# Rounding the last block's weights by magnitude, with signs split off on ScalarE

## What was changed

ScalarE writes the sign of each piece into a ring of four tiles and its absolute value over the piece (`split`); VectorE then takes block maxima of the absolute values, masks the exponent of the 16 maxima, forms the magic number and subtracts the piece from it; GpSimd makes one subtraction, into the output tile; VectorE clips the upper side and multiplies by the sign. VectorE and GpSimd now share one magic tile, so `scaled` of a piece waits until GpSimd is through with the one before, and the clip of that one stands between its limits and its magic number. The output ring has five tiles instead of six, and the next load into a raw tile waits for VectorE instead of GpSimd. ScalarE's program gets 34 splits among its other work.

```diff
@@ -70,7 +70,8 @@
 EXPO = 0x7F800000
 BOTH = 2 * HF
 MX_RING = 4
-MX_OUT_RING = 6
+MX_OUT_RING = 5
+SIGN_RING = 4
 
 H0, WN = 8, D // P
 MASK_BIG = -float(2 ** 31)
@@ -87,6 +88,7 @@
...
@@ -1149,15 +1151,16 @@
 
     PIECES = 2 * MT + KT * len(DOWN_PARTS)
 
-    def __init__(self, chip, region, nf4):
+    def __init__(self, chip, region, nf4, gap):
         self.chip, sem, take = chip, chip.sem, region.take
         self.raw = [take(D) for _ in range(MX_RING)]
+        nb = D // MXB
+        self.am = [gap.take(nb) for _ in range(2)]
+        self.mlow = [gap.take(nb) for _ in range(2)]
+        self.lim = [gap.take(nb, BF16) for _ in range(2)]
+        self.magic, self.less = take(D), take(D)
         self.out = [take(D, BF16) for _ in range(MX_OUT_RING)]
-        nb = D // MXB
-        self.am = [take(nb) for _ in range(2)]
-        self.mlow = [take(nb) for _ in range(2)]
-        self.lim, self.nlim = ([take(nb, BF16) for _ in range(2)] for _ in range(2))
-        self.ex = [take(D) for _ in range(2)]
+        self.sign = [gap.take(D, BF16)] + [take(D, BF16) for _ in range(SIGN_RING - 1)]
         self.wgu = take(KT * BOTH, BF16).rearrange("p (k h) -> p k h", k=KT)
         self.wd = take(MT * D, BF16).rearrange("p (m d) -> p m d", m=MT)
 
@@ -1165,7 +1168,8 @@
         self.s_wl = own + nf4.s_wl[0:MX_RING - 3]
         self.landed_before = [0] * 3 + [16 * PER_CHUNK * len(range(u, CHUNKS, RAW_RING)) for u in range(MX_RING - 3)]
         self.s_sc = sem("mxw_scale_step")
-        self.s_sub = sem("mxw_round_step")
+        self.s_sub = sem("mxw_rounded")
+        self.s_sign = sem("mxw_signs_ready")
         self.s_clip = sem("mxw_clip_step")
         self.s_t = sem("mxw_transposed")
         self.s_w = sem("mxw_stored")
@@ -1183,44 +1187,80 @@
     def loaded(self, sp, p):
         src, r, c = self.piece(p)
         if p >= MX_RING:
-            sp.wait_ge(self.s_sub, 2 * (p - MX_RING + 1))
+            sp.wait_ge(self.s_sc, 6 * (p - MX_RING + 1))
         sp.dma_start(self.raw[p % MX_RING][0:r, 0:c], src).then_inc(self.s_wl[p % MX_RING], 16)
 
-    def limits(self, p):
+    def landed(self, engine, p):
+        engine.wait_ge(self.s_wl[p % MX_RING], self.landed_before[p % MX_RING] + 16 * (p // MX_RING + 1))
+
+    def split(self, act, pieces):
+
+        for p in pieces:
+            _, r, c = self.piece(p)
+            raw = self.raw[p % MX_RING][0:r, 0:c]
+            self.landed(act, p)
+            if p >= SIGN_RING:
+                act.wait_ge(self.s_clip, 2 * (p - SIGN_RING + 1))
+            self.chip.nc.scalar.activation(self.sign[p % SIGN_RING][0:r, 0:c], raw, ACT.Sign).then_inc(self.s_sign, 1)
+            act.wait_ge(self.s_sign, 2 * p + 1)
+            self.chip.nc.scalar.activation(raw, raw, ACT.Abs).then_inc(self.s_sign, 1)
+
+    def block_limits(self, dve, p):
+
+        nc, at = self.chip.nc, 6 * p
         _, r, c = self.piece(p)
-        return [t[p % 2][0:r, 0:c // MXB] for t in (self.am, self.mlow, self.lim, self.nlim)]
+        am, mlow, lim = (t[p % 2][0:r, 0:c // MXB] for t in (self.am, self.mlow, self.lim))
+        dve.wait_ge(self.s_sign, 2 * p + 2)
+        nc.vector.tensor_reduce(am, by_block(self.raw[p % MX_RING][0:r, 0:c]), AX.X, ALU.max)\
+            .then_inc(self.s_sc, 1)
+        dve.wait_ge(self.s_sc, at + 1)
+        nc.vector.tensor_scalar(am.bitcast(U32), am.bitcast(U32), EXPO, None, ALU.bitwise_and).then_inc(self.s_sc, 1)
+        dve.wait_ge(self.s_sc, at + 2)
+        nc.vector.tensor_scalar(mlow, am, 0.25 * 1.5 * 2.0 ** 22, None, ALU.mult).then_inc(self.s_sc, 1)
+        nc.vector.tensor_scalar(lim, am, 1.5, None, ALU.mult).then_inc(self.s_sc, 1)
 
     def scaled(self, dve, p):
+
+        nc, at = self.chip.nc, 6 * p
         _, r, c = self.piece(p)
-        dve.wait_ge(self.s_wl[p % MX_RING], self.landed_before[p % MX_RING] + 16 * (p // MX_RING + 1))
-        if p >= 2:
-            dve.wait_ge(self.s_sub, 2 * (p - 1))
-        mx_magic(self.chip.nc, dve, self.s_sc, 6 * p, self.raw[p % MX_RING][0:r, 0:c], self.ex[p % 2][0:r, 0:c],
-                 *self.limits(p), 1)
+        src, magic, less = (t[0:r, 0:c] for t in (self.raw[p % MX_RING], self.magic, self.less))
+        dve.wait_ge(self.s_sc, at + 3)
+        if p:
+            dve.wait_ge(self.s_sub, p)
+        nc.vector.scalar_tensor_tensor(out=by_element(magic), in0=by_element(src), scalar=2.0 ** 22,
+                                       in1=per_element(self.mlow[p % 2][0:r, 0:c // MXB]), op0=ALU.mult, op1=ALU.max)\
+            .then_inc(self.s_sc, 1)
+        dve.wait_ge(self.s_sc, at + 5)
+        nc.vector.tensor_tensor(less, magic, src, ALU.subtract).then_inc(self.s_sc, 1)
 
     def rounded(self, pool, p):
+
+        _, r, c = self.piece(p)
+        pool.wait_ge(self.s_sc, 6 * p + 6)
+        if p >= MX_OUT_RING:
+            pool.wait_ge(self.s_t, p - MX_OUT_RING + 1)
+        self.chip.nc.gpsimd.tensor_tensor(self.out[p % MX_OUT_RING][0:r, 0:c], self.magic[0:r, 0:c], self.less[0:r, 0:c],
+                                          ALU.subtract).then_inc(self.s_sub, 1)
+
+    def clipped(self, dve, p):
+
         nc = self.chip.nc
         _, r, c = self.piece(p)
-        src, ex = self.raw[p % MX_RING][0:r, 0:c], self.ex[p % 2][0:r, 0:c]
-        pool.wait_ge(self.s_sc, 6 * p + 6)
-        nc.gpsimd.tensor_tensor(src, src, ex, ALU.add).then_inc(self.s_sub, 1)
-        pool.wait_ge(self.s_sub, 2 * p + 1)
-        if p >= MX_OUT_RING:
-            pool.wait_ge(self.s_t, p - MX_OUT_RING + 1)
-        nc.gpsimd.tensor_tensor(self.out[p % MX_OUT_RING][0:r, 0:c], src, ex, ALU.subtract).then_inc(self.s_sub, 1)
-
-    def clipped(self, dve, p):
-        _, r, c = self.piece(p)
-        dve.wait_ge(self.s_sub, 2 * p + 2)
+        out, sign = self.out[p % MX_OUT_RING][0:r, 0:c], self.sign[p % SIGN_RING][0:r, 0:c]
+        dve.wait_ge(self.s_sub, p + 1)
         dve.wait_ge(self.s_sc, 6 * p + 6)
-        mx_clipped(self.chip.nc, dve, self.s_clip, 2 * p, self.out[p % MX_OUT_RING][0:r, 0:c], *self.limits(p)[2:])
+        nc.vector.tensor_tensor(by_element(out), by_element(out), per_element(self.lim[p % 2][0:r, 0:c // MXB]), ALU.min)\
+            .then_inc(self.s_clip, 1)
+        dve.wait_ge(self.s_clip, 2 * p + 1)
+        nc.vector.tensor_tensor(out, out, sign, ALU.mult).then_inc(self.s_clip, 1)
 
     def steps(self, dve, pieces):
 
         for p in pieces:
-            self.scaled(dve, p)
+            self.block_limits(dve, p)
             if p:
                 self.clipped(dve, p - 1)
+            self.scaled(dve, p)
 
     def transposes(self, pe, pieces):
         for p in pieces:
...
@@ -2297,48 +2343,73 @@
                     if c == 2:
                         h_t_stored(chip, act, 2, 0)
                 nf4.silus(act, nf4.tiles_of(CHUNKS - 2))
+                act.wait_ge(nf4.s_used, LEVELS * CHUNKS)
+                mxw.split(act, range(0, 3))
                 for n in nf4.tiles_of(CHUNKS - 1):
                     nf4.stored(act, n)
                 nf4.silus(act, nf4.tiles_of(CHUNKS - 1))
+                mxw.split(act, range(3, 4))
                 mxw.stores(act, range(0, 2))
+                mxw.split(act, range(4, 5))
 
                 act.wait_ge(chip.s_x, 2)
                 a2.query_loads(act)
                 a1.query_exponentials(act)
                 a1.outputs_copied(act)
+                mxw.split(act, range(5, 6))
                 a2.keys_stored(act, 0)
+                mxw.split(act, range(6, 7))
                 f1.scalar(act)
+                mxw.split(act, range(7, 8))
                 mxw.stores(act, range(2, 3))
                 a2.values_stored(act, 0)
+                mxw.split(act, range(8, 9))
                 mxw.stores(act, range(3, 5))
+                mxw.split(act, range(9, 11))
 
                 h_t_stored(chip, act, 6, 2)
                 a2.keys_stored(act, 1)
+                mxw.split(act, range(11, 12))
                 mxw.stores(act, range(5, 6))
                 for r in range(KV2):
                     a2.queries_stored(act, r)
+                    mxw.split(act, range(12 + r, 13 + r))
                     mxw.stores(act, (range(6, 7), range(7, 9), range(9, 11), range(11, 13))[r])
                 a2.values_stored(act, 1)
+                mxw.split(act, range(16, 17))
                 mxw.stores(act, range(13, 14))
                 for n in range(2 * KV2):
                     a2.exponential(act, n)
+                    if n in (1, 3, 5):
+                        mxw.split(act, range(17 + n // 2, 18 + n // 2))
                     if n in (2, 4, 6):
                         mxw.stores(act, range(13 + n // 2, 14 + n // 2))
                 a3.queries_weighted(act)
-                mxw.stores(act, range(17, 22))
+                for p in range(20, 24):
+                    mxw.split(act, range(p, p + 1))
+                    mxw.stores(act, range(p - 3, p - 2))
+                mxw.stores(act, range(21, 22))
+                mxw.split(act, range(24, 25))
```

(24 more changed lines are left out.)

## What the kernel has to compute

```python
def _quant_elem(x, mbits):
    emin = 0.0
    max_norm = (2.0 - 2.0 ** (-mbits)) * 2.0 ** EMAX      # EMAX = 2
    ax = jnp.abs(x)
    e = jnp.floor(jnp.log2(jnp.maximum(ax, 2.0 ** (-30))))
    e = jnp.maximum(e, emin)
    step = jnp.exp2(e - mbits)
    q = jnp.round(x / step) * step
    return jnp.clip(q, -max_norm, max_norm)

def _mx_quant(x, mbits):
    xb = x.reshape(s[:-1] + (s[-1] // BLOCK, BLOCK))      # BLOCK = 32
    amax = jnp.max(jnp.abs(xb), axis=-1, keepdims=True)
    shared_exp = jnp.floor(jnp.log2(jnp.where(amax > 0, amax, 1.0))) - EMAX
    scale = jnp.exp2(shared_exp)
    q = _quant_elem(xb / scale, mbits) * scale
    ...

def _mx_linear(x, w):
    return jnp.matmul(_mx_quant(x, 3), _mx_quant(w, 1).T)

gate = _mx_linear(x, w_gate)       # w_gate, w_up: 1376 x 512
up = _mx_linear(x, w_up)
return _mx_linear(jax.nn.silu(gate) * up, w_down)      # w_down: 512 x 1376
```

## Where the time went without the edit

| | |
|---|---|
| three runs, median (lowest, highest) | 454.33 us (452.95, 454.79) |
| profiled execution, slowest core | span 459.3 us |
| spans of the eight cores | 448.4 to 459.3 us |
| TensorE matmuls, busy | 382.7 us (83%) |
| VectorE, busy | 399.5 us (87%) |
| ScalarE, busy | 205.5 us (45%) |
| GpSimd, busy | 109.4 us (24%) |
| chain that ended last | PE 40%, DVE 33%, ACT 12%, issue 10% |

### Profiler output for the unedited kernel

How to read it: one execution, slowest core, us unless ns; L and a number is a source line. 1 busy time by engine, 2 the same in 40 slices (tenths; PEclk the granted TensorE clock), 3 DMA queues, 4 the chain that set the end, 5 groups by cost and what they waited for, 6 DMA issues and landing times.

```text
span 459.3 us, 7551 instructions; the slowest of 8 cores (448.4 to 459.3 us)
## 1 busy us (share of the span) xinstructions
PE 382.7 (83%) x2821; PEld 247.8 (54%) x2821; DVE 399.5 (87%) x655; ACT 205.5 (45%) x656; POOL 109.4 (24%) x110
## 2 busy tenths in 40 slices
PE   3689889798898999998887792849966998958997
PEld 3435435355564566656675492723423768626865
DVE  4699989999997899898388999999999779998592
ACT  3266785979998998941210121204401111220210
POOL 2500000100000000004224544435525336243040
PEclk9757999989998999999798997959998788876888
DMA  5600932022102100205433762243111104100000
GB/s 114 231 17 13 311 108 71 0 70 69 37 34 69 44 15 1 69 1 206 133 166 121 208 210 60 80 151 131 41 39 46 46 2 100 33 16 1 1 1 23
DMA packets 15814, 35.51 MB, mean 77 GB/s; under 512 B 3105, under 2 KB 5025, under 8 KB 14882
## 3 DMA queue, kind: packets, MB, share of 16 engines
q1 hardware_dynamic: 15634, 31.89, 22.4%
q10 hardware_dynamic: 144, 3.15, 1.9%
HBM read 33.65 MB, written 0.26 MB: 74 GB/s over the span
## 4 chain that ended last, share of the span: by engine, by line
PE 40%; DVE 33%; ACT 12%; issue 10%; DMA 2%; POOL 2%; SPq 1%; DVEq 0%; ACTq 0%; POOLq 0%
PE bank L353 16%; PE bank L209 8%; DVE region_nf L1097 6%; DVE region_nf L1095 6%; ACT region_nf L394 5%; DVE region_nf L1103 4%; DVE region_nf L1110 4%; ACT region_nf L305 3%; PE bank L443 3%; DVE region_nf L341 2%; DMA region_scratch<-in_mask 2%; PE bank L494 2%; PE bank L418 1%; DVE region_scratch L1454 1%; ACT region_nf L487 1%
## 5 line engine op out<-in xcount | busy, mean ns | idle before, releaser
L341 DVE TENSOR_SCALAR region_nf<-region_nf 128x1536 f16<-128x1536 f32 x157 | 138.8, 952 | 7.3 <-ACT region_nf L305 5.8
L353 PE MATMUL bank<-region_nf 128*128 128x512 f16 x495 | 128.4, 400 | 9.2 <-ACT region_nf L394 6.6
L1206 POOL TENSOR_TENSOR region_nf<-region_nf 128x512 f32<-128x512 f32 (+2 forms) x34 | 45.3, 1332 | 226.6 <-DVE region_nf L1103 226.6
L353 PEld LDWEIGHTS bank<-region_nf 128*128 128x128 f16 x495 | 47.5, 101 | 65.9 <-issue 13.7
L209 PE MATMUL bank<-ones,ident 128*128 128x128 bf16 x962 | 74.0, 246 | 1.9 <-POOL nf_shift L260 1.9
L209 PEld LDWEIGHTS bank<-ones,ident 128*128 128x128 bf16 x962 | 69.2, 113 | 7.1 <-issue 2.9
L305 ACT ACTIVATE region_nf<-region_nf,nf_rec 128x64 f32<-128x64 f32 x240 | 60.8, 405 | 7.6 <-DVE nf_rec L292 7.6
L1110 DVE TENSOR_TENSOR region_nf<-region_nf 128x512 bf16<-128x512 bf16 (+2 forms) x68 | 58.1, 854 | 2.0 <-POOL region_nf L1210 0.8
L394 ACT ACTIVATE region_nf<-bank,nf_absmax_scaled 128x64 f32<-128x64 f32 x238 | 49.6, 392 | 12.2 <-PE bank L353 7.7
L1210 POOL TENSOR_TENSOR region_nf<-region_nf 128x512 bf16<-128x512 f32 (+2 forms) x34 | 43.7, 1285 | 2.7
L1255 ACT COPY region_nf<-bank 128x512 bf16<-128x512 bf16 (+1 forms) x22 | 12.7, 575 | 59.1 <-PE bank L1244 59.1
(11 more groups left out here) (273 smaller groups left out, 513.7 us busy)
## 6 DMA issues: line engine op xcount, KB each, us to landing
region_nf<-in_l_w SPq DMA_DIRECT2D x30, 256.0 KB, 3.7
region_nf<-in_l_wq ACTq DMA_DIRECT2D x1, 3072.0 KB, 11.8
region_nf<-in_l_wo SPq DMA_DIRECT2D x4, 768.0 KB, 5.2
region_nf<-in_l_w_gate SPq DMA_DIRECT2D x10, 256.0 KB, 2.7
region_nf<-in_l_w_up SPq DMA_DIRECT2D x10, 256.0 KB, 2.9
region_nf<-in_l_w_down SPq DMA_DIRECT2D x8, 256.0 KB, 2.9
region_l<-in_l_worg SPq DMA_DIRECT2D x1, 1024.0 KB, 9.7
region_l<-in_l_down SPq DMA_DIRECT2D x1, 1024.0 KB, 12.6
```

What stands on the lines that cost most here:

```text
L341: self.chip.nc.vector.tensor_scalar(side, self.raw[c % RAW_RING], BOUNDS[i], step, ALU.is_le if i < ZERO else ALU.is_gt, ALU.mult).then_in ...
L353: mm = self.chip.nc.tensor.matmul(self.chip.bank(5 + j), self.fold[:, i, :], self.sides[at % SIDE_RING][:, j * D:(j + 1) * D], start=(i == ...
L1206: nc.gpsimd.tensor_tensor(src, src, ex, ALU.add).then_inc(self.s_sub, 1)
```

## A guess before measuring

The prediction took VectorE to set the pace from about 200 us on. 20 us from 22 pieces, less 2 for the start, 1 unexplained and 6 for TensorE and stalls, gave about 11 us less: 443 us, between 434 and 453.

## Timing with the edit

The edit saved 4.6% of the run time.

The changed kernel takes 433.01 us (median of 4 runs, 432.82 to 434.81) against 454.31 us, a ratio of 0.9542 (95% interval 0.9518 to 0.9565): 21.3 us less. Profiled, its slowest core has a span of 431.1 us (cores 421.5 to 431.1) where that of before had 459.3 us. The slowest cores of the two profiles differ by more than the median times do: the slowest core of before had a mean granted TensorE clock of 0.883 of full speed and those of after 0.937.

The account below looks back on a forecast made before the run.

Parts of the forecast that it names:

- the saving per piece: VectorE's work on each weight piece: about 4.3 us instead of 5.18 us, so 0.9 us less per piece.
- the pair of clip and sign: VectorE's upper clip and sign multiplication per piece: from 0.87 towards 0.58 us each, 1.2 us together in the sum.
- The waiting for GpSimd: VectorE's remaining wait for GpSimd in each piece, estimated at 0.4 us.
- 1 us for which no reason was given: A term of 1 us taken off the 20 us gain in the net sum, without explanation.
- How many pieces keep it: Of the 34 weight pieces, 22 were taken to keep the 0.9 us saving: 20 us.
- the 7 us set aside: Taken off the gain: 6 us for TensorE's work, its fillers and stalls behind ScalarE, and 1 us unexplained.
- The last attention: Three pieces at 397 to 413 us give nothing back net, waiting until ScalarE has split piece 29.
- The start: Piece 0's split waits for the level matmuls: about 4 us lost, some 2 given back by pieces 1 and 2.
- Stalls: In the attentions, TensorE's own work or fillers ending last, with stalls behind ScalarE, lose 6 us of the gain.
- The way to a slower kernel: ScalarE's in-order splits hold up VectorE and attentions by 1 us or more per piece: 462 us; slower, chance 0.12.

## Afterwards

### Why the prediction had the right direction and too small a size

I forecast 443 us, 434 to 453, and the kernel took 433.0. That it would be faster, that VectorE sets the pace in most of the time from about 200 us on, and that less GpSimd beside it would shorten its passes, was right. The gain was put at 11 us and is 21.3.

**Main cause of the outcome.** VectorE waits for GpSimd less. Of the old kernel's 5.18 us per piece, 2.02 us was VectorE passes held up until the GpSimd pass beside them ended: with GpSimd's passes cut to 16 columns from the seventh piece on, and VectorE's instructions as they were, a piece took 3.16 us and the kernel 416.6 us (ratio 0.9114). In the changed kernel a piece takes 3.78 us with about 0.24 us of such waiting. One idle GpSimd pass per piece added to the changed kernel, whose result nobody needs, took the ratio to the kernel before from 0.9542 back to 0.9824 (448.1 us). The buffers, the loads and ScalarE's share are those of the changed kernel in that run and those of the old kernel in the other, so they don't carry the gain. Nor does TensorE's granted clock, which rose in the third attention from 0.89 to 0.98 or 1.00: VectorE waited there for only 2.7 of 95.7 us before. The new sequence is not less work for VectorE: without the waiting it is 0.4 us a piece dearer than the old one. Two things help. One pass remains of two: the old kernel without GpSimd's first pass took 4.10 us a piece, of which 0.9 is still waiting. And the pass that remains starts 0.16 us behind the block maximum, whose duration is 1.02 us beside a GpSimd pass and without one; that leaves 0.24 us of waiting.

The Trainium skill, "SBUF — State Buffer", section "Who interferes with whom", says that GpSimd's SBUF ports are VectorE's second pair, that the loser of that pair "fully blocks" until the other's instruction is over, and that a reduction on this chip never contends. The traces agree: held passes over 512 columns end 0.28 us after the GpSimd pass does, those over 16 elements 0.03 us after it, and the maximum keeps its 1.02 us.

**The step that failed: the saving per piece.** I put a piece at about 4.3 us, 0.9 us below the old one; it is 3.78, 1.4 us below. The term that was mis-sized is the pair of clip and sign, at 0.58 us each. I took that for the price of such a pass with GpSimd out of the way, from the mean of six clips in the last feed-forward part. But GpSimd works in that part too, and the mean was mixed: five took 0.42 us and one 1.37 us, held itself by a GpSimd pass that ends at 444.82 us, 0.28 us before it:

```profile
443.28 1.82 DVE L1110 TENSOR_TENSOR region_scratch<-region_scratch 128x512 bf16<-128x512 bf16 x2
443.44 1.38 POOL L1134 TENSOR_TENSOR region_scratch<-region_scratch 128x512 f32<-128x512 f32 x1 [0.96 <-DVE region_scratch L1103]
```

The free price is 0.42 us, and the two passes take 0.80 us together from start to start, not 1.2. The waiting for GpSimd was put at 0.4 us and is 0.24.

With 1.4 us in place of 0.9 for the same 22 pieces, and the other terms as they stood, the sum would have been about 22 us. That this is so near 21.3 is in part luck, as the next paragraphs show. The sum also held 1 us for which no reason was given; no run shows it.

**How many pieces keep it.** I let 22 pieces count. The third attention, with 16, gave 20.0 us of the 22 that 16 times 1.4 would be. The feed-forward part before it, with 5, gave 3.5, the one behind it, with 2, gave 2.0. With 1.8 from the last attention the pieces gave 27.3 us, where 22 times 1.4, less the 7 us set aside, is 24.

**The last attention.** I expected three pieces to give nothing net there, because VectorE would wait until ScalarE had split piece 29. The wait is there, 3.0 us, and VectorE's stretch from the end of the score maxima to the attention's division, four pieces, took 18.9 us before and 17.8 after. The wait stands in the first line here, beside one for TensorE, from VectorE's waits after (columns: us in total, times, longest; its total of 11.9 us also has the wait for piece 0, 7.7 us, told below):

```profile
DVE region_scratch L1214 <- ACT region_nf L1206: 11.9, 3, 7.7
...
DVE neg_max L1861 <- PE bank L1788: 2.3, 1, 2.3
```

With three splits ahead of the exponentials VectorE waited for splits for 8.8 us in all instead of 11.9, and the stage fell from 50.0 to 46.9 us. The stage's eight pieces together gave 1.8 us, so the loss was wider than I had it. A further part lies ahead of the score maxima: VectorE is through with its first three pieces sooner and waits 2.3 us for the scores, which TensorE starts only after its row of 50 small matmuls that nobody reads (4.6 us, 359.83 to 364.41 us). The maxima begin 16.9 us into the stage before and 17.0 after. No run took those matmuls away, so that they are what holds the scores up is read from the order alone.

**The start.** I reckoned 2 us lost, net. The end of the first feed-forward part moved from 219.1 to 222.4 us, but the first 77 us, in which the programs are the same, differ by some us from core to core. From the first attention's update to the end of that part it is 142.2 us before and 146.3 after, and 144.1 in the kernel with the early splits, whose program is the same up to there. So the start cost 2 to 4 us. VectorE stood 7.7 us until ScalarE had split piece 0:

```profile
206.71 2.84 PE L445 MATMUL bank<-h_tr,region_nf 128*128 128x128 f32 x24
...
208.69 0.28 ACT L454 ACTIVATE region_nf<-bank 128x128 f32<-128x128 f32 x1 [5.08 <-PE bank L445]
208.87 0.62 ACT L1204 ACTIVATE region_scratch<-region_nf 128x512 bf16<-128x512 f32 x1
209.52 0.63 ACT L1206 ACTIVATE region_nf<-region_nf 128x512 f32<-128x512 f32 x1
...
210.26 1.01 DVE L1214 TENSOR_REDUCE region_scratch<-region_nf 128x16 f32<-128x512 f32 x1 [7.71 <-ACT region_nf L1206]
```

I had the split begin with the end of the level matmuls; it came later still, at 208.87 us, behind an activation that waited for a result of TensorE's next 24 matmuls, which start at 206.71.

**Stalls.** I set aside 6 us for TensorE's own work and for stalls behind ScalarE in all. Of the waits told above, 3.0 us is for ScalarE and 2.3 for TensorE. The way to a slower kernel, 1 us or more per piece behind ScalarE's 34 splits, did not come: a split takes about 1.25 us of ScalarE, and VectorE waited for one three times in all.

### What to carry to other kernels

When VectorE and GpSimd share work piece by piece, look in the timeline at where each VectorE pass ends relative to the GpSimd pass beside it: ends that follow GpSimd's by a constant are waiting shown as work. Count a pass moved to GpSimd at what it holds up on VectorE, here up to 1.1 us each, and let it start beside a reduction. Before a mean duration serves as the free price of a pass, look at its smallest and largest; and when work is split off to an engine with a fixed order, put it ahead of what that engine has to wait for, where the inputs allow.

### What I had not expected of the hardware

- A held pass need not be a large one: a scaling of 16 elements took 1.02 us instead of 0.17 when a GpSimd pass of 1.06 us had started 0.07 us before it.
- The waiting moves to whichever pass comes next: with a cast of 96x512 between the clips and the mask, the cast took 1.48 us instead of 0.42 and the mask 0.41 instead of about 1.5.
- An idle pass on GpSimd per piece, whose result nothing waits for, cost the changed kernel 2.8% of the time of the kernel before (ratio 0.9824 against 0.9542), and 9.3 us in the third attention alone.
